# Gated cross-attention with routed experts on one core: one weight transfer split in two, one issued by another engine, and a score tile moved ahead of a turn

## The edit

The load of pair 1 becomes two: its keys and values (128 KB), in second place on SP and with a semaphore of their own, `kv1_ld`, and its query weights (256 KB) behind them. The load of pair 0's query weights leaves SP's list and stands first in ScalarE's. PE's `keys_values(1)` waits for `kv1_ld`. In stage 2 PE does `scores(3)` ahead of `turn_x(2)`.

```diff
+        kv1_ld = sem("kv1_ld")
...
             sp.dma_start(ctx_kv0[:, :], ctxT_kv0).then_inc(ctx_ld, 16)
-            sp.dma_start(raw_kvq[:, 0, 2 * HD:], kvq[0, :, 2 * HD:]).then_inc(kvq_ld[0], 16)
-            sp.dma_start(raw_kvq[:, 1, :], kvq[1]).then_inc(kvq_ld[1], 16)
+            sp.dma_start(raw_kvq[:, 1, 0:2 * HD], kvq[1, :, 0:2 * HD]).then_inc(kv1_ld, 16)
+            sp.dma_start(raw_kvq[:, 1, 2 * HD:], kvq[1, :, 2 * HD:]).then_inc(kvq_ld[1], 16)
             sp.dma_start(raw_wo[:, 0, :], wo[0]).then_inc(wo_ld[0], 16)
...
-                    pe.wait_ge(kvq_ld[s], (n + 1) * 16)
+                    if isinstance(g, int) and g == 1:
+                        pe.wait_ge(kv1_ld, 16)
+                    else:
+                        pe.wait_ge(kvq_ld[s], (n + 1) * 16)
...
             turn_p(0, 0)
             turn_p(0, 1)
 
+            scores(3)
             turn_x(2)
-            scores(3)
             attend_and_turn(0)
...
+            act.dma_start(raw_kvq[:, 0, 2 * HD:], kvq[0, :, 2 * HD:]).then_inc(kvq_ld[0], 16)
             split_wq(0, 0, 0)
             split_k(0, 0)
             heads(0)
```

## The program it belongs to

```python
def reference(x, ctx, mask, g_xattn, g_ffn, Wq, Wk, Wv, Wo, gate_w, w1, w3, w2, sw1, sw3, sw2):
    # x (4, 256, 256), ctx (4, 64, 128); 16 heads of 128, 8 key/value heads; all float32
    h = layernorm(x)
    q, k, v = heads(h @ Wq), heads(ctx @ Wk), heads(ctx @ Wv)      # two query heads to a key head
    attn = softmax(where(mask, q @ k.T / sqrt(128), -inf))
    x = x + tanh(g_xattn) * (attn @ v) @ Wo
    t = layernorm(x)
    # 4 experts of 512, the best 2 for each of 1024 tokens, and a shared one of 256
    y = sum(combine[:, e] * (silu(t @ w1[e].T) * (t @ w3[e].T)) @ w2[e].T for e in range(4))
    y = y + (silu(t @ sw1.T) * (t @ sw3.T)) @ sw2.T
    return x + tanh(g_ffn) * y
```

## Where the time went without the edit

| | us |
|---|---|
| median of 3 runs | 243.32 |
| lowest and highest | 242.53, 243.35 |
| the profiled execution | 242.78 |
| its span in the trace | 241.0 |
| PE busy (share of the span) | 218.7 (91%) |
| VectorE, GpSimd, ScalarE busy | 151.2, 130.8, 119.7 |
| chain that ended last, share of PE | 70% |

### One profiled run, no edit

How to read it: one execution, slowest core, us unless ns; L and a number is a source line. 1 busy time by engine, 2 the same in 40 slices (tenths; PEclk the granted TensorE clock), 3 DMA queues, 4 the chain that set the end, 5 groups by cost and what they waited for, 6 DMA issues and landing times.

```text
span 241.0 us, 4750 instructions
## 1 busy us (share of the span) xinstructions
PE 218.7 (91%) x1490; PEld 187.2 (78%) x1490; DVE 151.2 (63%) x333; ACT 119.7 (50%) x244; POOL 130.8 (54%) x121
## 2 busy tenths in 40 slices
PE   3899999998999999977888999999999999999940
PEld 1777767786999989975776879888898889888930
DVE  0399979999887989776979695263343334234310
ACT  3377768729755566564724523444334443444220
POOL 4225222363859999857648934446554556454222
PEclk9999999999999999999999999999999999999995
DMA  6934438021221444223013401322243224322322
GB/s 194 303 109 152 170 117 272 36 65 65 65 90 67 152 155 152 88 68 109 22 44 91 131 24 22 66 47 46 45 65 69 44 46 62 68 47 24 36 32 23
DMA packets 12775, 20.99 MB, mean 87 GB/s; under 512 B 2032, under 2 KB 7664, under 8 KB 12752
## 3 DMA queue, kind: packets, MB, share of 16 engines
q1 hardware_dynamic: 9104, 15.71, 20.0%
q0 software_dynamic: 3648, 4.98, 12.7%
HBM read 16.10 MB, written 4.59 MB: 86 GB/s over the span
## 4 chain that ended last, share of the span: by engine, by line
PE 70%; DVE 11%; DMA 10%; issue 4%; ACT 2%; POOLq 1%; SPq 1%; ACTq 0%; DVEq 0%
PE bankQ L242 6%; DMA out_dram<-probs,tok 6%; PE bankQ L244 6%; PE bankQ L243 6%; PE bankP L242 6%; PE bankR L358 5%; PE bankP L244 5%; PE bankP L243 5%; PE bankS L242 5%; PE bankS L243 5%; PE bankS L244 5%; DMA raw<-kvq_dram 4%; PE bankR L554 3%; DVE spot L1107 2%; PE bankR L405 2%
## 5 line engine op out<-in xcount | busy, mean ns | idle before, releaser
L1441 POOL DMA_INDIRECT out_dram<-probs,tok x19 | 30.1, 1584 | 46.2 <-ACT probs L812 25.0
L1413 POOL TENSOR_TENSOR reg<-raw,reg 128x768 fp32r<-128x768 f32 x16 | 29.5, 1846 | 4.6 <-ACT reg L766 4.4
L1432 POOL DMA_INDIRECT probs<-x2d,tok x19 | 20.5, 1079 | 9.0 <-issue 8.1
L1381 POOL TENSOR_TENSOR w_lo<-raw,w_hi 128x512 fp32r<-128x512 f32 x8 | 10.4, 1298 | 24.0 <-ACT w_hi L690 24.0
L242 PE MATMUL bankS<-reg,hT 128*128 x76 | 21.6, 284 | 1.9 <-DVE hT L1214 1.9
L1214 DVE TENSOR_TENSOR hT<-bankR,hT 128x512 fp32r<-128x512 f32 x19 | 13.1, 691 | 15.2 <-ACT hT L796 15.2
L812 ACT ACTIVATE probs<-bankS,wgt_tab 128x256 f32<-128x256 f32 x14 | 6.6, 474 | 32.1 <-DMA out_dram<-probs,tok 24.8
L243 PE MATMUL bankS<-reg,hT 128*128 x76 | 21.6, 284 | 0.0
L244 PE MATMUL bankS<-reg,hT 128*128 x76 | 21.5, 283 | 0.0
L1205 DVE TENSOR_TENSOR gT_lo<-bankS,gT_hi 128x256 fp32r<-128x256 f32 x19 | 8.0, 423 | 21.4 <-ACT gT_hi L786 21.4
L1394 POOL TENSOR_TENSOR probs<-probs,rcp 128x1024 f32<-128x1024 f32 x8 | 15.2, 1906 | 5.8 <-DVE rcp L1007 5.7
(11 more groups left out here) (232 smaller groups left out, 693.9 us busy)
## 6 DMA issues: line engine op xcount, KB each, us to landing
raw<-ffn_dram SPq DMA_DIRECT2D x18, 384.0 KB, 3.3
raw<-kvq_dram SPq DMA_DIRECT2D x7, 384.0 KB, 3.5
probs<-wo_dram SPq DMA_DIRECT2D x8, 256.0 KB, 2.7
x_sb<-x_dram SPq DMA_DIRECT2D x1, 1024.0 KB, 6.0
x2d<-xn SPq DMA_DIRECT2D x8, 128.0 KB, 1.7
out_dram<-x_sb SPq DMA_DIRECT2D x8, 128.0 KB, 1.7
probs<-x2d,tok POOLq DMA_INDIRECT x19, 2.9
out_dram<-probs,tok POOLq DMA_INDIRECT x19, 3.8
```

Source lines behind the costliest of these rows:

```text
L1381: pool.tensor_tensor(w_lo[:, s, 0:2 * D], raw_kvq[:, s, 2 * HD:KVQ], w_hi[:, s, 0:2 * D].bitcast(F32), ALU.subtract).then_inc(wq_lo, 1)
L1413: pool.tensor_tensor(lo, raw[:, (m + 2) % RS, :], hi.bitcast(F32), ALU.subtract).then_inc(wf_lo, 1)
L1432: pool.indirect_dma_start(out=x_blk[:, i % 4, :], out_offset=None, in_=x2d[:, :], in_offset=bass.IndirectOffsetOnAxis(ap=tok[:, i:i + 1], ...
L1441: pool.indirect_dma_start(out=out[:, :], out_offset=bass.IndirectOffsetOnAxis(ap=tok[:, i:i + 1], axis=0), in_=y_blk[:, i % 4, :], in_offs ...
```

## Expected

PE, busy for 91% of the span, was taken as the bound, so its gaps counted. Start 1.2 us plus swap 1.25 us gave 2.45 off 243.05, forecast 240.6 us, range 239.5 to 242.1.

## On the chip

The changed kernel takes 240.63 us (median of 12 runs, 239.82 to 242.30), the kernel before 243.02 (median of 12, 241.34 to 244.33). The forecast was 240.6. The profiled execution took 241.17 us and its span is 239.4, against 242.78 and 241.0 before: 1.6 us less, where the medians differ by 2.4.

The account below looks back on a forecast made before the run.

Parts of the forecast that it names:

- Rival (3): At the start the clock rises early and the context is not late: 2.2 + 1.25, 239.6 us; chance 0.09.
- rival (2): The swap gives nothing because ScalarE and VectorE hold PE up in the next tile: 241.85 us; chance 0.10.
- Rival (1): The start gives only its low end, context sharing and no earlier clock rise: 0.55 + 1.25, 241.25 us; chance 0.16.
- The swap: In stage 2, near 55 us, scores(3) ahead of turn_x(2) closes PE's gap: 1.25 us, bounds 0.9 and 1.4.
- The two narrow places: PE at attend(1) needs add_attention(0), at turn_x2(1) read_logits(0); gain 0.9 us if each costs some tenths.
- The start: The new transfers close PE's 1.34 us gap before pair 1: 1.2 us won, between 0.55 and 2.2.
- The context's delay: At the start, ScalarE's transfer shares the engines and makes the context 0 to 0.55 us late; 0.5 taken.
- then the context lands when the second did: At the start, two transfers issued together share the engines, so the context lands at about 4.06 us.
- The clock: When PE's slow matmuls end at the start: query_side(0) gains 0.85 us if at 7.8, loses 0.3 if at 10.9.
- the early case: Slow matmuls end 3.8 us after unbroken work starts at 4.0, so at 7.8: 0.85 us more at query_side(0).
- Later iterations take it over unchanged: After the start, SP's weight loads wait for PE's counts and move along, so the start's 1.2 us is kept.
- Rival (4): ScalarE's transfer of pair 0's query weights lands late; slower after 8.3 us; chance 0.06 up to the point, 0.04 beyond.

Follow-up runs that it names:

- e1: The kernel before with only the swap (scores(3) ahead of turn_x(2)); 241.75 us, ratio 0.9964.
- e2: The changed kernel with the swap undone, so the new transfers alone; 241.92 us, ratio 0.9975.
- e5: The changed kernel run again unaltered, on another chip; 240.58 us, ratio 0.9914.
- e10: e9 with six matmuls on a constant, read by nobody, ahead of pair 0 on PE; 240.30 us, ratio 0.9886.
- e11: e10 with SP issuing x (1 MB) behind pair 3's load instead of behind pair 2's; 242.56 us, ratio 0.9966.
- e3: The changed kernel with pair 0's query weights issued by SP in third place, nothing by ScalarE; 240.28 us, ratio 0.9910.
- e6: The changed kernel with seven matmuls on a constant, read by nobody, ahead of pair 0 on PE; 239.86 us, ratio 0.9864.
- e7: e4 with seven matmuls on a constant, read by nobody, ahead of pair 0 on PE; 240.33 us, ratio 0.9899.
- e9: The changed kernel with all first loads on SP in the old order, pair 1 still split; 239.86 us, ratio 0.9856.
- e4: The changed kernel with pair 1 whole (384 KB) in second place on SP, ScalarE still issuing pair 0's query weights; 240.03 us, ratio 0.9894.

## Afterwards

### Why the prediction was right

**The whole.** 240.6 was forecast, 240.63 measured; 2.45 us of gain from 243.05, 2.39 by the medians. That the two agree to a tenth owes something to errors that cancel, and to luck: the changed kernel's runs spread over 2.5 us, and the interval of the ratio, taken from 243.02, goes from 240.3 to 241.7. Rival (3) lies outside it, rival (2) just outside. Rival (1), 241.25, lies inside, and the one profile of the changed kernel looks like it at the start; only the medians and the later profiles speak for more.

**The swap.** The term was 1.25 us, bounds 0.9 and 1.4. By the profile it is 1.82 - 0.57 = 1.25 at attend(0), where the prediction had 1.35 to 1.4. It had let the eight turns end at 54.86, by 0.11 us each from 53.98; their own row gives 1.04 us, to 55.02, and the next row an idle time of 1.05, so the gap was 1.05 and not 1.20. That misreading is nearly the whole of the difference. At add_attention(4) 1.61 - 0.57 = 1.04 is left; 0.12 us of the loss is attend(0)'s first matmul, which now follows turns and takes 0.24. e1 gives 1.16 by its medians. The two narrow places held: at turn_x2(1), 78.56 before and 76.94 after, the lead is 1.62, and PE has no wait of 0.2 us or more in these tiles. ScalarE waits 1.8 us for turn_x(2), with exponent(2) behind it, as the prediction laid out, and it costs nothing. Rival (2) falls.

**The start.** The term was 1.2 us, between 0.55 and 2.2; e2's medians give 0.99, the profiles before and after 0.64 at the end of output_side(0), those of e5 and e2 1.13 and 1.63. Its steps did worse than its sum. The context's delay was mis-sized: 0.5, at most 0.55, against 0.6 to 1.2 in seven profiles (3.4 to 3.9 us instead of 2.7 to 2.8). The step that failed is "then the context lands when the second did": ScalarE's own transfer landed at 4.5 to 4.9, also later than the 4.06 of before. Of the signs that the prediction named, PE went on to pair 1 with no wait, but started at 4.30 and not near 4.0, and the slow steps ended at 10.6, with query_side(0), and not before 9; in e5 they did (8.9). The rule cited from the page "DMA: Bandwidth & Descriptors" of the Trainium skill, section "Issuing engines are not separate DMA queues", that the transfers interleave, agrees with these traces in direction (2.7 to 3.4 and more), and what I drew from it against the move to ScalarE was right; that more is lost than the sharing explains is beyond it.

One thing helped that I had left out: two pairs of matmuls in a row save the restart, so pair 1 takes 0.85 us for its first two and not 1.22. That is why 8.08 fits my 8.15 in spite of the later start.

**The clock.** I bounded it by 0.85 gained and 0.3 lost and took a value between, from one rise seen once. The last slow step began 3.8 us after 6.92 and ended 4.0 us after it, which makes the early case 0.2 us later and changes nothing in the sum. The first profile had the bad end (the twelve matmuls took 2.54 us; 2.56 was the bound), e5 and e2 a better one (the slow steps of e5 end by 8.9, output_side(0) at 12.0 and, in e2, at 11.5). What stays open is what sets the moment: no version put it in one place, not even the ones with PE busy from 1.06 (e10 and e11, with the same code up to there, are 1.6 us apart).

**"Later iterations take it over unchanged"** holds for the changed kernel to 0.07 us (40.8 and 40.9 in the table), though PE waited for pair 6's load in the kernel before already, which I had not seen. It was wrong for larger leads. When pair 0 ends near 11 or before, pair 3's load meets x and PE waits (e3, e6, e7, e10); in e9, with 11.52, pair 4's load was long and PE waited too. Beside the changed kernel's profile this takes 0.1 to 0.5 us, and rival (3), 239.6, could have met it. It is too little to explain why the medians of e6, e7 and e10 are within 0.8 us of the changed kernel. In their profiles most of the lead is left: the spans are 237.2, 238.4 and 237.8 against 239.4 and 238.8 (changed, e5). These profiles came out 0.2 to 0.9 us under the medians of their kernels and the changed kernel's 0.5 above its own, so a part of the lead is the draw; how large a part is open. Rival (4) falls: pair 0's weights landed at 4.5 to 4.9, against a turning point of 8.3.

**Which part did it.** The prediction gave the closed gap to the split. e4 shows that the second place does it without the split, and e9 that the split in third place leaves 0.2 us. And the move to ScalarE, one of the three parts, costs 0.6 us or more of PE's start; e9, which leaves it out, is at 239.86, the best with e6. Its interval, 0.9817 to 0.9896, overlaps the changed kernel's, 0.9889 to 0.9946, only at the edge. It may well be faster, but six runs on another chip don't settle it.

### What to carry to other kernels

Before a transfer is moved to another engine's queue to save 0.4 us of issue, look at what is issued in the same moment: the one that everything waits for lost more than that. A gap on the engine that bounds is worth its length only as far as the next resource keeps up, so set the time that each later load takes (here 3.0 to 3.6 us, at times 4.0 to 4.5) against the time from its issue until it is asked for (3.9 to 3.25), and look for the big transfer that the shifted loads will meet. And a gap at the start is a draw: one profile showed 1.34 us, another of the same code 0.35.

### What was not expected of the hardware

Two 256 KB transfers issued at 0.81 us from SP and ScalarE landed after 3.4 to 3.9 and 3.7 to 4.1 us; one issued alone at that moment landed after 2.7 to 2.8. That is seven profiles and six, without an exception. In the changed kernel's the engines moved 20 GB/s from 2.0 to 2.5 us. The printed granted clock is 1.00 throughout the start, while matmuls of 256 columns are 0.21 us apart (the 1.2 GHz level) until a moment that lay between 6.5 and 10.9 us in all but e6, e7 and e11, where it had come by 5.7; only the steps of the chain show it.
